# Adjacency, batch-norm, attention and recurrent layers on eight cores: norms in smaller steps, and part of a float32 product as three float32r products

### What is the reference?

```python
x = layernorm(x + euler(x, adj))                     # L0: 8 Euler steps
# L1: A_hat from adj; batch norms over all 16 x 512 rows
agg = einsum('nm,bmd->bnd', A_hat, x)
h = relu(batchnorm(agg @ W1.T + b1, g1, be1))        # 128 -> 256 features
out = batchnorm(h @ W2.T + b2, g2, be2)              # 256 -> 128
x = layernorm(x + out)
# L2: causal attention with adj added to the scores
x = layernorm(x + softmax(mask(q @ k.T * scale + adj)) @ v @ Wo)
# L3: two graph layers, then LSTMs over windows of 1, 2, 3, 4 rows
h = relu(adj @ (x @ Wg0 + bg0)); h = relu(adj @ (h @ Wg1 + bg1))
for p in 1..4: h[:, last row of each window of p] = lstm_last(p, windows(h, p))
x = layernorm(x + h)
```

### What was edited?

The statistics of both batch norms are joined in steps (batches 0 to 6, 7 to 12, then the last three with those two sums), each half of the hidden features by itself, and GpSimd is left with the power alone; addition of the small constant goes to VectorE. The shift of the second batch norm is added by TensorE. Both layer norms of the two own batches, and the transposes and copies behind the first, go in halves. Attention interleaves the two batches. The high and low parts of the matrix for the third layer are made later. In batches t with t % 4 != 0 the second half of the second product is made of three float32r products; VectorE makes the low part of the relu in two instructions (`hidden_low`). The first LSTM window's input products are also split in three.

```diff
+def in_parts(t):
+    return t % 4 != 0
+def parts_to(t):
+    return t - (t + 3) // 4
...
         s3.close()
         s1b.close()
+        r1h, r1l = LWs, Tl[:, 2:4, :]
+        w2h, w2l = Tl[:, 0, 0:P], Tl[:, 1, 0:P]
+        r1s = low[:, 3 * OWN * N:3 * OWN * N + N]
+        LWh, LWl = (LWs[:, k, :] for k in range(2))
+        h3h, h3l = x3h, x3l
         ga, cc, ig, tc, state = wide[:, :, 0:GATES, :], x2T, qT, vs, yb
...
-            act.wait_ge(s["n_agg"], B)
-            for k in range(NT):
-                copy(Th[:, k, :], adjT[:, k, :], "t_cp")
-            act.wait_ge(s["bn_sc"], 2)
+            copy(w2h[:, :], w2t[:, 1, :], "w_split")
             def hidden(t, u):
                 if late(t):
                     act.wait_ge(s["n_w2"], t - 1)
                 for h in range(HT):
-                    act.activation(r1[:, u, h, :], y1[:, h, bass.ds(t, 1), :].rearrange("p b n -> p (b n)"),
+                    if t == 0:
+                        act.wait_ge(s["bn_sc"], 2 * (h + 1))
+                    act.activation(r1h[:, u, :] if h and in_parts(t) else r1[:, u, h, :], y1[:, h, bass.ds(t, 1), :].rearrange("p b n -> p (b n)"),
                                    ACT.Relu, scale=bsc[:, h:h + 1], bias=bsh[:, h:h + 1]).then_inc(s["n_r"], 1)
...
             act.activation(dscr[:, 0:1], mhalf[:, 0:1], ACT.Exp)
-            batch_norms_done(act)
-            for b in range(OWN):
-                act.wait_ge(s["a_t2"], b + 1)
-                copy(x2T[:, b, :], ps[:, 4 * b + 3, :], "a_x2T")
...
+            for k in range(NT):
+                copy(Th[:, k, :], adjT[:, k, :], "t_cp")
...
+            turned_second(0)
+            queries(0)
+            values(0)
+            turned_second(1)
+            exponents(0, 0, 1)
+            queries(1)
+            exponents(0, 1, NT)
+            exponents(1, 0, NT)
+            act.wait_ge(s["a_pt"], 1)
+            copy(pT[:, 0, 2, 0:256], ps[:, 2, 0:256], "a_pts")
+            values(1)
+            act.wait_ge(s["a_pt"], 2)
+            copy(pT[:, 1, 0, :], ps[:, 4, :], "a_pts")
+            copy(pT[:, 1, 2, 0:256], ps[:, 6, 0:256], "a_pts")
+            act.wait_ge(s["ld_lstm"], 16 * SKIPS)
+            copy(LWh, LW[:, 0, 0, :], "w_split")
+            for b in range(OWN):
+                for k in range(NT):
+                    act.wait_ge(s["a_x3"], NT * b + k + 1)
+                    copy(x3h[:, b, k * P:(k + 1) * P], xn[:, k, b, :], "k_hi")
             for b in range(OWN):
...
-                act.activation(H3[:, b, :], ps[:, 4 * b + 3, :], ACT.Relu).then_inc(s["k_h3"], 1)
+                act.activation(h3h[:, b, :], ps[:, 4 * b + 3, :], ACT.Relu).then_inc(s["k_h3"], 1)
...
-                        dve.bn_stats(bst1[:, h, bass.ds(b, 1), :].rearrange("p b k -> p (b k)"),
-                                     ps[:, 2 + 2 * u + h, :]).then_inc(s["n_st"], 1)
...
+                        dve.bn_stats(statistics(h, b), ps[:, 2 + 2 * u + h, :]).then_inc(s["n_st"], 1)
+                        if b == B - 1:
+                            whole(h, HT * b + h + 1)
+                    for f, (_, z) in enumerate(FOLDS):
+                        if b == z - 1:
+                            partial(range(HT), f, HT * z)
...
+                a, z = FOLDS[f]
+                before = (HT + 1) * f if columns[0] < HT else (HT + 1) * 2 + 2 * f
+                dve.wait_ge(s["n_st"], n)
+                for c in columns:
+                    raw = bst1[:, c, a:z, :] if c < HT else bst2[:, a:z, :]
+                    dve.bn_aggr(fin[:, c, 0, 3 * f + 1:3 * f + 3], raw.rearrange("p b k -> p (b k)"))\
+                       .then_inc(s["bn_pre"], 1)
+                dve.wait_ge(s["bn_pre"], before + len(columns))
+                sums = fin[:, columns[0]:columns[-1] + 1, 0, 3 * f + 2]
+                dve.tensor_scalar(sums, sums, float((z - a) * N), None, ALU.mult).then_inc(s["bn_pre"], 1)
+            def whole(c, n):
+                dve.wait_ge(s["n_st"], n)
+                dve.wait_ge(s["bn_pre"], (HT + 1) * 2 if c < HT else (HT + 1) * 2 + 4)
+                dve.wait_ge(s["c_const"], 3)
+                dve.bn_aggr(bmv[:, c, :], fin[:, c, :, :].rearrange("p b k -> p (b k)")).then_inc(s["bn_ag"], 1)
+                dve.wait_ge(s["bn_ag"], c + 1)
+                dve.tensor_scalar(bve[:, c:c + 1], bmv[:, c:c + 1, 1], EPS, None, ALU.add).then_inc(s["bn_ve"], 1)
+            def minus_mean(c, bias):
+                dve.wait_ge(s["bn_ag"], c + 1)
+                dve.scalar_tensor_tensor(bms[:, c:c + 1], bmv[:, c:c + 1, 0], -1.0, bias, ALU.mult, ALU.subtract)\
+                   .then_inc(s["bn_ms"], 1)
+            def fold(c, gam, bet):
+                dve.wait_ge(s["bn_rs"], c + 1)
+                dve.tensor_tensor(bsc[:, c:c + 1], brs[:, c:c + 1], gam, ALU.mult).then_inc(s["bn_sc"], 1)
+                dve.wait_ge(s["bn_ms"], c + 1)
+                dve.wait_ge(s["bn_sc"], 2 * c + 1)
+                dve.scalar_tensor_tensor(bsh[:, c:c + 1], bms[:, c:c + 1], bsc[:, c:c + 1], bet,
+                                         ALU.mult, ALU.add).then_inc(s["bn_sc"], 1)
             dve.tensor_tensor(lbias[:, :, :], lb[:, 0, :, :], lb[:, 1, :, :], ALU.add).then_inc(s["lw_b"], 1)
             pipeline(gcn, B, 2)
-            dve.wait_ge(s["n_st"], HT * B)
             for h in range(HT):
-                dve.bn_aggr(bmv[:, h, :], bst1[:, h, :, :].rearrange("p b k -> p (b k)")).then_inc(s["bn_ag"], 1)
-            dve.wait_ge(s["bn_ag"], HT)
-            dve.tensor_tensor(bmv[:, 0:HT, 0], bmv[:, 0:HT, 0], b1c, ALU.add).then_inc(s["bn_ag"], 1)
-            dve.wait_ge(s["bn_ag"], HT + 1)
-            fold(0, 2, g1c, be1c, 1)
-            for k in range(NT):
-                dve.wait_ge(s["t_cp"], k + 1)
-                sub(Th[:, k, :], Tl[:, k, :], adjT[:, k, :], "t_lo")
+                minus_mean(h, b1c[:, h:h + 1])
...
+            def hidden_low(t):
+                dve.tensor_scalar(r1s[:, :], y1[:, 1, t, :], bsc[:, 1:2], bsh[:, 1:2], ALU.mult, ALU.add)\
+                   .then_inc(s["n_rl"], 1)
+                dve.wait_ge(s["n_rl"], 2 * parts_to(t) + 1)
+                dve.wait_ge(s["n_r"], HT * (t + 1))
+                if late(t):
+                    dve.wait_ge(s["n_w2"], t - 1)
+                dve.scalar_tensor_tensor(r1l[:, t % 2, :], r1s[:, :], 0.0, r1h[:, t % 2, :].bitcast(F32),
+                                         ALU.max, ALU.subtract).then_inc(s["n_rl"], 1)
...
             def outputs(t, u):
+                if t + 1 < B and in_parts(t + 1):
+                    if parts_to(t + 1):
+                        dve.wait_ge(s["n_rl"], 2 * parts_to(t + 1))
+                    hidden_low(t + 1)
                 dve.wait_ge(s["n_w2"], t + 1)
                 if t < OWN:
                     dve.tensor_scalar(y2[:, t, :], ps[:, 2 + u, :], b2c, None, ALU.add)
-                dve.bn_stats(bst2[:, t, :], ps[:, 2 + u, :]).then_inc(s["n_st"], 1)
+                dve.bn_stats(statistics(HT, t), ps[:, 2 + u, :]).then_inc(s["n_st"], 1)
+                for f, (_, z) in enumerate(FOLDS):
+                    if t == z - 1:
+                        partial((HT,), f, HT * B + z)
             pipeline(outputs, B, 0)
-            dve.wait_ge(s["n_st"], (HT + 1) * B)
-            dve.bn_aggr(bmv[:, 2, :], bst2[:, :, :].rearrange("p b k -> p (b k)")).then_inc(s["bn_ag"], 1)
...
+            whole(HT, (HT + 1) * B)
+            minus_mean(HT, b2c)
+            dve.wait_ge(s["bn_rs"], HT + 1)
+            dve.tensor_tensor(bsc[:, 2:3], brs[:, 2:3], g2c, ALU.mult).then_inc(s["bn_sc"], 1)
...
-            for b in range(OWN):
-                dve.tensor_scalar(zs[:, b, :], y2[:, b, :], bsc[:, 2:3], bsh[:, 2:3], ALU.mult, ALU.add)\
-                   .then_inc(s["a_z"], 1)
-            for b in range(OWN):
-                dve.wait_ge(s["a_t1"], b + 1)
-                norm_stats(rows4(ps[:, 4 * b + 1, :]), stats[:, b], mv[:, b], s["l_st"], s["l_ag"], b + 1)
-            for b in range(OWN):
-                dve.wait_ge(s["l_rs"], b + 1)
-                normalise(rows4(x2s[:, b, :]), rows4(ps[:, 4 * b + 1, :]), mv[:, b], rstd[:, b], s["a_x2"])
+            dve.wait_ge(s["bn_ms"], HT + 1)
+            for b in range(OWN):
+                for half in range(2):
+                    cols_ = slice(2 * P * half, 2 * P * (half + 1))
+                    dve.tensor_scalar(zs[:, b, cols_], y2[:, b, cols_], bms[:, 2:3], bsc[:, 2:3], ALU.add, ALU.mult)\
+                       .then_inc(s["a_z"], 1)
+            def half_stats(tiles, st, m, v, n):
+                dve.nop(nofuse=True)
+                for k in range(2):
+                    ins_ = dve.bn_stats(st[:, k, :], tiles[k])
+                ins_.then_inc(s["l_st"], 1)
+                dve.wait_ge(s["l_st"], n)
+                dve.nop(nofuse=True)
+                for k in range(2):
+                    ins_ = dve.bn_aggr(m[:, k, :], st[:, k, :])
+                ins_.then_inc(s["l_ag"], 1)
+                dve.wait_ge(s["l_ag"], n)
```

(185 more changed lines are left out.)

98 lines of the change are left out of this document (42 added, 56 removed).

### What does the profiler show before the change?

How to read it: one execution, slowest core, us unless ns; L and a number is a source line. 1 busy time by engine, 2 the same in 40 slices (tenths; PEclk the granted TensorE clock), 3 DMA queues, 4 the chain that set the end, 5 groups by cost and what they waited for, 6 DMA issues and landing times.

```text
span 512.4 us, 6474 instructions; the slowest of 8 cores (511.2 to 512.4 us)
## 1 busy us (share of the span) xinstructions
PE 495.3 (97%) x2326; PEld 406.2 (79%) x2326; DVE 293.5 (57%) x784; ACT 219.6 (43%) x453; POOL 37.2 (7%) x70
## 2 busy tenths in 40 slices
PE   6999999999999999999999999999998999899995
PEld 4788999899899898998998978888873446676884
DVE  6868545454565454744555579666666355613575
ACT  5733222212262221523222434665559836146764
POOL 0000000000120000300002103000001010200004
PEclk9999999999999999999999999999999999999998
DMA  7402111101102011011000000022003000010001
GB/s 169 142 9 75 41 42 41 42 1 42 41 5 59 21 42 43 0 42 41 1 1 1 0 0 2 1 66 99 1 4 99 1 0 1 2 42 1 0 1 41
DMA packets 15343, 16.16 MB, mean 32 GB/s; under 512 B 1104, under 2 KB 10960, under 8 KB 15312
## 3 DMA queue, kind: packets, MB, share of 16 engines
q1 hardware_dynamic: 15312, 15.76, 10.9%
HBM read 14.70 MB, written 0.52 MB: 30 GB/s over the span
## 4 chain that ended last, share of the span: by engine, by line
PE 89%; DVE 4%; ACT 3%; POOL 1%; issue 1%; DMA 1%; POOLq 0%; SPq 0%; DVEq 0%
PE banks L1357 16%; PE banks L1356 16%; PE banks L1355 16%; PE banks L1487 6%; PE banks L1489 6%; PE banks L1488 6%; PE banks L1595 5%; PE banks L1727 5%; PE banks L1384 4%; ACT wide L748 2%; PE banks L1350 1%; DMA adj_rows<-in_adj 1%; PE banks L1635 1%; PE banks L1752 1%; POOL rstd L428 1%
## 5 line engine op out<-in xcount | busy, mean ns | idle before, releaser
L1357 PE MATMUL banks<-Eh,Vl 128*128 128x384 f32 x192 | 64.3, 335 | 0.0
L1355 PE MATMUL banks<-Eh,Vh 128*128 128x384 f32 x192 | 64.3, 335 | 0.0
L1356 PE MATMUL banks<-El,Vh 128*128 128x384 f32 x192 | 64.2, 335 | 0.0
L1357 PE MATMUL banks<-Mh,xl 128*128 128x512 f32 x128 | 50.1, 391 | 0.0
L1355 PE MATMUL banks<-Mh,xh 128*128 128x512 f32 x128 | 50.1, 391 | 0.0
L1356 PE MATMUL banks<-Ml,xh 128*128 128x512 f32 x128 | 50.0, 391 | 0.0
L957 DVE TENSOR_TENSOR S<-banks,Cb 128x256 f32<-128x256 f32 x64 | 27.1, 423 | 37.3 <-PE banks L1357 37.3
L482 ACT ACTIVATE S2h<-S 128x512 fp32r<-128x512 f32 (+1 forms) x19 | 10.7, 565 | 80.5 <-DVE xn L959 80.5
L544 ACT ACTIVATE xn<-xn,znm,zrs 128x128 f32<-128x128 f32 x64 | 26.4, 483 | 34.6 <-DVE znm L932 34.6
L482 ACT ACTIVATE Vh<-banks 128x512 fp32r<-128x512 f32 x32 | 19.1, 598 | 45.5 <-PE banks L1357 45.4
L767 DVE TENSOR_TENSOR Vl<-banks,Vh 128x512 fp32r<-128x512 f32 x32 | 22.1, 691 | 27.7 <-ACT Vh L482 27.7
(11 more groups left out here) (240 smaller groups left out, 1056.7 us busy)
## 6 DMA issues: line engine op xcount, KB each, us to landing
xs<-in_x SPq DMA_DIRECT2D x16, 256.0 KB, 3.2
xsT<-in_xT SPq DMA_DIRECT2D x16, 256.0 KB, 3.5
LW<-in_lw SPq DMA_DIRECT2D x4, 512.0 KB, 7.7
adj_rows<-in_adj SPq DMA_DIRECT2D x4, 256.0 KB, 5.2
adjT<-in_adjT SPq DMA_DIRECT2D x1, 1024.0 KB, 10.4
adjm<-in_adj SPq DMA_DIRECT2D x1, 1024.0 KB, 6.9
spare<-xn SPq DMA_DIRECT2D x16, 32.0 KB, 1.9
early<-in_later SPq DMA_DIRECT2D x1, 384.0 KB, 9.3
```

The source lines that it names most:

```text
L1355: pe.matmul(dst, lh, rh, start=(k == 0), stop=False)
L1356: pe.matmul(dst, lh, rl, start=False, stop=False)
L1357: mm = pe.matmul(dst, ll, rh, start=False, stop=(k == len(pairs) - 1))
```

### What were the times without the change?

| | us |
|---|---|
| time, median of 3 (lowest to highest) | 514.38 (514.12 to 514.57) |
| profiled execution | 514.48 |
| its span on the slowest core | 512.4 |
| busy: TensorE / VectorE / ScalarE / GpSimd | 495.3 / 293.5 / 219.6 / 37.2 |
| second product in the chain that ended last (start to its last matmul's end) | 387.27 to 415.01 |
| attention in that chain, from the first transpose to the last product with the values | 424.59 to 438.38 |
| ScalarE's relu of the second product (L683, 32 of them) | 24.1 |
| granted TensorE clock, 325 to 480 us / 480 to 512 us | 1.00 / 0.95 |

### What was expected?

It took TensorE to set the second product before the change, and chains of hand-overs the norms, attention and windows. 7.5 us less and 2 us more gave 5.5 us off 514.4: 508.9 us, between 506.0 and 512.0 us.

### What happened to the run time?

Faster: a run takes 0.68% less time than it did.

The changed kernel takes 511.17 us, the kernel before on the same chip 514.48 us: ratio 0.9932, 95% interval 0.9912 to 0.9951, so 3.3 us faster.

The account below looks back on a forecast made before the run.

Parts of the forecast that it names:

- the second product gets longer, not shorter: Second product: three float32r products save TensorE 2.2 us over 12 batches, but VectorE cannot keep up; stage about 2 us longer.
- two early copies: Second product: extra VectorE work besides the batches in parts, 1.5 us.
- the partial joins: Second product: extra VectorE work for joining statistics in steps, about 1 us.
- a first wait: Second product: VectorE waits 3 us at first for ScalarE's two batches.
- the first join: First batch norm: the 1.05 us join shrinks and one half's chain runs under the other's statistics; 2 us less.
- the second layer norm: Second layer norm, with copies by block: 1.2 us less.
- the first window's products: First LSTM window: input products, 3.45 us in the chain, lose about 0.7 us.
- Attention in its new order: Attention with its two batches interleaved: a gain of about 0.7 us.
- the second batch norm, the first layer norm and attention up to the values together: Three claims: second join 1 us less, first layer norm in halves 1.7 us, attention in its new order about 0.7 us.
- TensorE falling to the lower clock: Attention: more short waits and fewer filler products lower TensorE's clock, its 14 us double in part; 517 us; slower 0.04.

### Why was the prediction near the mark and where it was wrong?

**The main cause of the outcome.** The kernel is faster because the norms hand over sooner. With the second product back in float32 and 160 unused bytes that bring the first graph product's tiles back to a placement as quick as before, so that the reordered norms with the split first LSTM products and the new attention order are all that is left, the kernel took 509.5 us against 514.5 us, 5.0 us less. The three stretches that gain most are the first batch norm (4.98 to 2.70 us), second batch norm with first layer norm (10.90 to 8.60 us) and second layer norm with third graph product (13.37 to 11.58 us); which of the changes within a stretch brings how much was not tried. The split product and a shift of tiles give back 1.3 us of this by the medians, 1.8 us by the ratios and 2.2 us by the mean span of a core, which leaves the 3.3 us measured (3.1 us by the mean span of a core).

**Right in its direction: the second product gets longer, not shorter.** The prediction was that TensorE would save 2.2 us there, that VectorE would not keep up, with 1.9 us for a batch in parts, two early copies, the partial joins and a first wait, and that the stage would take 2 us more; it took 1.35 us more. With the product back in float32 it fell from 29.85 to 28.57 us, and with one of VectorE's two instructions for the low part left out to 28.69 us. The traces show where: the extra terms count, the pace of a batch does not. Batches 1 and 2, in which VectorE has the early copies to do, took 2.31 and 2.46 us instead of 1.72 us, and batch 14, behind a partial join, 1.99 us; batches 3 to 13 took 1.70 us on average, a little less than before. Four of them take 6.76 us where the prediction had 6.5 us, so the split saves 0.1 us on four batches and not 0.4 us.

**Right: the first join, 2 us less** (2.28 us), **the second layer norm, 1.2 us less** (1.79 us) and **the first window's products, 0.7 us less** (0.71 us). In the two norms the engines wait for one another in turn, so a shorter step shortens the path. In the window TensorE's own products lie on the path: eight records of float32 took 3.45 us in the kernel before, and twelve products of float32r at 0.23 us take 2.7 us.

**Wrong: "Attention in its new order gains about 0.7 us".** It took 1.16 us longer from its first query product to its first product with the values, 11.34 us against 10.18 us. Starting with one batch early did bring the first query product 2.30 us nearer to the end of the second product, but part of the work was only moved behind it: the transposes of the second batch's rows (0.43 us) now lie in the stretch, and so does a wait of 0.47 us for ScalarE's copy of the second batch's queries. This is read from the traces and was not tried by itself. For the second batch norm, the first layer norm and attention up to the values together the forecast was 3.4 us less, and 1.14 us came.

**Wrong by omission: the first graph product.** The sum took all before the first join as unchanged. Its products took 393 ns instead of 389 ns each and the stage 1.52 us more, 1.2 us of it by the place of its tiles and 0.3 us by a wait for VectorE at its start. Nothing but 96 unused bytes ahead of its tiles made the kernel before 0.9 us slower (ratio 1.0022, 1.0009 to 1.0034) and this stage 1.17 us longer; 160 bytes in the changed kernel took 1.20 us off the stage again. These two steps, +1.9 us for attention and +1.5 us here, are more than the whole distance between 508.9 us forecast and 511.2 us measured; the smaller loss in the second product and larger gains in the first join and the second layer norm made up for 1.5 us. That the time still lies in the range of 506.0 to 512.0 us is owed in part to this luck: by the stages 2.8 us were gained where the steps of the prediction add up to 5.5 us.

**Not so: TensorE falling to the lower clock**, the strongest way to a slower kernel. In the changed kernel the granted clock is 1.00 up to 505 us, through the whole of attention, and lower only in the last 4 us, when TensorE has next to nothing left to do.

### What carries over to other kernels?

Where two engines share a stage, add up the work of both before moving work from the one that is full to the one that waits, and do so for the first batches by themselves: 0.18 us saved for TensorE cost VectorE 1.2 us a batch, which it could bear in the middle of the stage (1.70 us a batch against 1.72 us) and not at its start (2.31 and 2.46 us). A head start is worth only what is not moved behind it: count the work and the waits that now lie between the early start and the next point that counts. And when a change adds or resizes a tile, compare the durations of untouched instructions first: a stage of 288 products paid 1.2 us here for where its operands lie, about a third of the 3.3 us that the whole change brought.

### What did the runs show of the hardware?

The start address of operands in SBUF changes the pace of float32r products. With tiles 96 bytes further on, and no instruction changed, the median product of 128x512 in the first graph product took 393 ns instead of 389 ns, and 256 bytes further on 389 ns again. The Trainium skill (SBUF — State Buffer, section Operand start alignment) asks that an operand start at a multiple of its element size; all three placements are multiples of 4 bytes, so these runs show a difference in time between placements that this rule all allows. Which property of the address counts is open: the Euler stage's tiles moved by 288 bytes in the changed kernel, and its products of 128x512 took 391 ns on both pages, and in the kernel before with the 96 bytes no stage behind the first graph product changed by more than 0.02 us.
